# Gathering the source-ordered x rows of all 28 chunks in the W1 stage of a graph kernel

### What is the reference?

```python
def hconv(x, W, att, b, row, col):
    xw = x @ W
    logits = leaky_relu((xw @ a_i)[row] + (xw @ a_j)[col], 0.2)
    alpha = segment_softmax(logits, col, N)
    edge_feat = B_inv[:, None] * segment_sum(alpha[:, None] * xw[row], col, N)
    out = D_inv[:, None] * segment_sum(alpha[:, None] * edge_feat[col], row, N)
    return out + b

out1 = prelu(hconv(x, W1, att1, b1, row, col), a)
out1 = hconv(out1, W2, att2, b2, row, col) + x      # x is added to the rows here
x = layernorm(x + prelu(out1, a))
...
h = gelu(concat([x[src], edge_attr]) @ W1 + b1) ; m = h @ W2 + b2
x = layernorm(x + layernorm_affine(x + segment_sum(m, dst, N)))
```

### What was edited?

All 28 chunks are gathered into `x_src` in the W1 stage, through the same ring of two. The table has twice as many rows. In the W2 stage every chunk's x comes by one plain DMA from the table; only the two fix-up tiles at the end are still gathered there. The semaphores change with it.

```diff
-        x_src = dram("x_src", [EP // 2, D])
+        x_src = dram("x_src", [EP, D])
...
     def gather(self, gp):
-        n = C // 2
+        n = C
...
-                t = (2 * k + 1) * G + g
+                t = k * G + g
...
-        x_in, x_loaded = [sem(f"x_in{n}") for n in range(G)], sem("x_loaded")
+        x_loaded, x_fixed = [sem(f"x_loaded{n}") for n in range(2)], sem("x_fixed")
...
-                    for arrived in (x_in[0:n], [x_loaded])[slot]:
-                        pe.wait_ge(arrived, pair * 16 + 16)
+                    if n == G:
+                        pe.wait_ge(x_loaded[slot], pair * 16 + 16)
+                    else:
+                        pe.wait_ge(x_fixed, 16 * FIXED)
...
             for c in range(C + 4):
                 if c <= C:
                     wait(gp, added, c - 1)
...
-                    elif c % 2 == 0:
-                        gather(c)
                     else:
-                        gp.dma_start(xs[1][:, :, :], table[:, c // 2, :, :]).then_inc(x_loaded, 16)
+                        gp.dma_start(xs[c % 2][:, :, :], table[:, c, :, :]).then_inc(x_loaded[c % 2], 16)
                 if c >= 4:
                     scattered_chunk(gp, scattered, z_free, c - 4)
                 if 3 <= c < C + 3:
                     scatter_chunk(gp, B, "s_scatter", result, done, scattered, c - 3)
```

More of the change, by code:

```diff
@@ L2164, in _ @@
         def _(gp):
[L2165 to L2173, removed]
+            table = B["x_src"].rearrange("(p c g) d -> p c g d", c=C, g=G)
             for c in range(C + 4):
@@ L2178, in _ @@
                         for a in range(FIXED):
-                            wait(gp, x_in[a], 16 * (c // 2))
                             gp.indirect_dma_start(out=xs[0][0:TH, a, :], out_offset=None, in_=B["x"],
                                                   in_offset=bass.IndirectOffsetOnAxis(ap=B["fix_x"][0:TH, a:a + 1], axis=0))\
-                              .then_inc(x_in[a], 16)
-                    elif c % 2 == 0:
-                        gather(c)
+                              .then_inc(x_fixed, 16)
                     else:
-                        gp.dma_start(xs[1][:, :, :], table[:, c // 2, :, :]).then_inc(x_loaded, 16)
+                        gp.dma_start(xs[c % 2][:, :, :], table[:, c, :, :]).then_inc(x_loaded[c % 2], 16)
                 if c >= 4:
```

### What does the profiler show before the change?

One profiled execution on the slowest core, in us unless ns is written; L12 is line 12 of the kernel. 1 busy time (PEld: TensorE's weight loads), 2 busy tenths in 40 slices (PEclk: granted clock), 3 DMA queues, 4 the chain that ended last, 5 costly groups with the idle time before them and its releaser, 6 DMA issues. The chain is left out here.

```text
span 3768.3 us, 40353 instructions
## 1 busy us (share of the span) xinstructions
PE 1378.1 (37%) x4314; PEld 807.1 (21%) x4314; DVE 2845.9 (76%) x13000; ACT 1807.9 (48%) x7178; POOL 2343.7 (62%) x2412
## 2 busy tenths in 40 slices
PE   0011210003544635555500553777772441222231
PEld 0000100001223522222200221554451110222220
DVE  7875663645987968999978896766764888777875
ACT  0001223104872218888730784766764883354553
POOL 7756764766774537777710775456655772477776
PEclk9996555556777867777755775777775555555555
DMA  2213331024545634444303553344433441333332
GB/s 59 64 46 101 124 119 20 1 101 132 153 134 161 193 95 120 130 131 130 114 15 151 143 151 113 113 123 138 120 113 93 149 155 55 53 73 77 72 72 47
DMA packets 210231, 391.48 MB, mean 104 GB/s; under 512 B 52155, under 2 KB 133233, under 8 KB 208318
## 3 DMA queue, kind: packets, MB, share of 16 engines
q1 hardware_dynamic: 130270, 241.94, 19.0%
q0 software_dynamic: 77952, 140.46, 16.7%
q10 hardware_dynamic: 1888, 7.89, 0.6%
HBM read 216.57 MB, written 176.55 MB: 104 GB/s over the span
## 5 line engine op out<-in xcount | busy, mean ns | idle before, releaser
L1383 POOL DMA_INDIRECT big<-sums,s_dstart_i x392 | 376.5, 961 | 270.0 <-issue 138.3
L2208 POOL DMA_INDIRECT out_rows<-g_result,s_scatter x196 | 202.3, 1032 | 169.4 <-DVE g_result L1998 107.3
L2515 POOL DMA_INDIRECT v_y<-mixed,dst_start_i x196 | 188.5, 961 | 155.0 <-POOLq L970 89.7
L906 POOL DMA_INDIRECT gd_ring<-in_x,dst_gather x196 | 186.0, 949 | 99.1 <-issue 58.2
L2208 POOL DMA_INDIRECT out_rows<-v_result,d_scatter x196 | 196.9, 1005 | 77.0 <-issue 57.3
L1318 POOL DMA_INDIRECT back<-record,edge_of x196 | 191.6, 977 | 84.9 <-issue 54.9
L2250 POOL DMA_INDIRECT big<-mixed_m,src_start_i x196 | 188.7, 963 | 73.9 <-issue 59.4
L612 POOL DMA_INDIRECT big<-in_x,src_gather x196 | 190.8, 974 | 67.4 <-issue 61.2
L1072 POOL DMA_INDIRECT big<-hidden,src_start_i x196 | 188.0, 959 | 66.9 <-issue 57.3
L1075 POOL DMA_INDIRECT aj<-hidden_aj,dst_start_i x196 | 188.6, 962 | 59.8 <-issue 59.5
L1018 DVE TENSOR_TENSOR_SCAN big<-psum,big 128x99 f32<-128x99 f32 x780 | 198.9, 339 | 24.4 <-ACT big L992 24.3
(11 more groups left out here) (601 smaller groups left out, 6897.8 us busy)
## 6 DMA issues: line engine op xcount, KB each, us to landing
sums<-big SPq DMA_DIRECT2D x14, 1848.0 KB
zc_x<-in_x SPq DMA_DIRECT2D x38, 625.0 KB
out_rows<-zc_result SPq DMA_DIRECT2D x38, 625.0 KB
zn_x<-in_x SPq DMA_DIRECT2D x36, 625.0 KB
out_rows<-zn_result SPq DMA_DIRECT2D x36, 625.0 KB
hidden<-h_hid SPq DMA_DIRECT2D x28, 462.0 KB
x_dst<-gd_ring SPq DMA_DIRECT2D x28, 448.0 KB, 2.6
hr_keys<-sorted_keys SPq DMA_DIRECT2D x28, 448.0 KB
```

Of the source, the lines that this page charges most:

```text
L906: gp.indirect_dma_start(out=ring[:, t % RING, :], out_offset=None, in_=B["x"], in_offset=bass.IndirectOffsetOnAxis(ap=B["dst_gather"][:, t ...
L1383: gp.indirect_dma_start(out=big[:, t, :], out_offset=None, in_=B["sums"][layer], in_offset=bass.IndirectOffsetOnAxis(ap=B["s_dstart_i"][:, ...
L2208: gp.indirect_dma_start(out=B["out"], out_offset=bass.IndirectOffsetOnAxis(ap=B[name][:, t:t + 1], axis=0), in_=result[c % 2][:, g, :], in ...
L2515: gp.indirect_dma_start(out=ys[c % 2][:, g, :], out_offset=None, in_=B["mixed"], in_offset=bass.IndirectOffsetOnAxis(ap=B["dst_start_i"][: ...
```

### What were the times without the change?

| what | before |
|---|---|
| time, median of 3 runs | 3764.25 us |
| profiled execution, time | 3770.03 us |
| profiled execution, span | 3768.3 us |
| VectorE (DVE) busy | 2845.9 us, 76% |
| GpSimd (POOL) busy | 2343.7 us, 62% |
| ScalarE (ACT) busy | 1807.9 us, 48% |
| TensorE (PE) busy | 1378.1 us, 37% |
| mean granted TensorE clock, share of full speed | 0.672 |

### What was predicted before the run?

Two sums decide: GpSimd's gathers, with little slack, lengthen W1 by 133 us; plain loads end W2's waits for rows, gaining 100 us. 3764 + 133 - 100 is about 3796 us, between 3774 and 3825.

### Did it help?

Slower: a run takes 1.0% more time than it did.

The changed kernel takes 3805.73 us (median of 4 runs, 3792.69 to 3811.47) where the kernel before takes 3764.36 us (4 runs, 3762.95 to 3766.64). The ratio is 1.0104, 95% interval 1.0075 to 1.0134: slower by about 41 us. The traced execution of the changed kernel took 3792.69 us, the fastest of its runs, and that of the kernel before 3770.03 us, longer than the four runs above, so the two traces show only 22.7 us of the difference in span (3791.0 less 3768.3).

What follows compares the result with a forecast made beforehand.

Steps and rivals of the forecast that it cites:

- GpSimd's gather chain outlasts VectorE's work: W1 stage: VectorE sets the end near 1372 us; GpSimd's 44.18 us idle holds only 44 us of fourteen more chunks.
- forecast as 133 us: W1 stage: fourteen more chunks cost 168 to 186 us, 44 fit the idle time, so the stage ends about 133 us later.
- Fourteen chunks: W1 stage: the added gather chunks on GpSimd at 12 to 13.3 us each, 168 to 186 us in all.
- The parts named for a chunk: W1 gather: 12.8 us, as seven gathers of 0.95 us, 0.31 us between them, near 3 us waiting for the store.
- the W2 stage alternates: W2 stage: even chunks wait for rows gathered behind seven scatters; steps of 21.8 and 13.7 us; plain loads bring rows in time.
- A pair of chunks: W2 stage: with plain loads a pair takes near 27.4 us, not 35.5, about 105 us over 13 pairs.
- The start of the stage: W2 stage: some 8 us gained at the start, besides the gain over the pairs.
- forecast as 100 us: W2 stage: gain of about 105 us over 13 pairs and some 8 us at the start, taken as 100 us.
- The count of pairs: W2 stage: 13 pairs of chunks were counted for the gain of about 105 us.
- The caution: W2 stage: TensorE's clock was low in part of each pair, so the steady pace may be nearer 14.5 us.
- the way to the other side: Both stages at their best, 125 us lost and 125 regained, about 3764 us; chance of within 0.2% 0.08, faster 0.05.

### Why was the prediction right?

The forecast was slower by about 32 us, 3796 us, between 3774 and 3825; two sets of runs measured 41.4 us and 30.2 us. The main cause of the slower time is the W1 stage: with the gathers of all 28 chunks put there and the W2 stage left as it was, the kernel took 3896.73 us against 3771.3 us, 125.4 us more. With the plain loads put into the W2 stage and the W1 stage left as it was (so that the even chunks' own rows are never fetched), it took 3682.01 us, 89.3 us less. Together that is 36 us more, 6 us above the second set, which ran together with these kernels, and 5 us below the first; the changed kernel's own runs spread by 12 to 19 us, so no third effect stands out.

- That GpSimd's gather chain outlasts VectorE's work and fixes the end of the W1 stage: right. Before, GpSimd had 44 us to spare ahead of the stage's last scatters. The moved work was about 166 us of its program: 97.2 us more of gather instructions (199.1 less 101.9), 25.9 us more between them, 36.1 us more of waiting for stores (76.9 less 40.8) and 14 more stores of 0.59 us, less 0.9 us at the last store. Some 41 us of that found room, because the scatters now start 3.16 us behind the last store; 125 us did not. With four ring buffers in place of two the 76.9 us of store waits vanished and the kernel took 3744.05 us, 57.4 us less than the changed kernel, which shows the chain at work.
- The size of that, forecast as 133 us: a little high. Fourteen chunks were put at 177 us in the middle and took 166; one was put at 12 us once the products had stopped, and took 11.6 us (1365.01 to 1376.60). The parts named for a chunk (seven gathers, the gaps, near 3 us of waiting) make only 11.5 us; the 12.8 us read from the trace of the kernel before hold 0.59 us of the store and one gather of 1.46 us as well.
- That the W2 stage alternates because an even chunk's gathers stand behind seven scatters, and that plain loads make all chunks alike: right in the main. A pair of chunks was forecast at 27.4 us and took 27.5 us where the stage ran undisturbed, in place of 35.5 us. The start of the stage was put at 8 us, and the first add came 15.8 us behind the first load in place of 24.3 us.
- The size of that, forecast as 100 us: a little high. The traced stage won 93 us, and the kernel with the plain loads alone won 89.3 us in the median. The forecast was 105 us over 13 pairs and 8 us at the start, taken down by 13 us to 100 because TensorE's clock might keep the steady pace nearer 14.5 than 13.7 us. The count of pairs was wrong: the trace before has twelve slow steps and not 13, which is 8 us less. The caution was right, in size too: from the third add to the last of a full chunk (2496.18 to 2851.33, 25 steps) the pace is 14.2 us, in all about 13 us more than 25 steps of 13.7 us. It came otherwise than forecast, not as an even pace but as four long steps, and that its size fits is luck.

Each of these four steps has a mean granted clock of 0.80 (windows of the changed kernel, from add to add; the clock is the last figure but two); the other steps from the third add on have 0.87 to 1.00.

```profile
2660.78:2678.06 17.28, 12.77 (x57) 8.72 (x56) 12.33 (x57) 12.84 (x49) 10.28 (x10) 0.80 0.55 159
2691.78:2708.51 16.73, 12.43 (x54) 8.38 (x53) 12.31 (x56) 12.83 (x49) 9.55 (x10) 0.80 0.57 163
2722.19:2739.11 16.92, 12.77 (x58) 8.73 (x57) 12.35 (x57) 12.84 (x49) 9.04 (x10) 0.80 0.58 166
2807.63:2823.84 16.21, 12.21 (x53) 8.43 (x53) 12.73 (x57) 12.73 (x49) 8.28 (x9) 0.80 0.64 182
```

In the step of 16.7 us TensorE waited 2.48 us for ScalarE and 1.82 us for x, with 1.83 us of products between, and then ran at 0.51; in the step of 13.7 us at 2766.49 it waited 2.00 and 1.52 us around the same products and stayed at 1.00 (the changed kernel, PE alone):

```profile
2770.04 1.83 PE L2051 MATMUL psum<-m1s,g_y_flipped 128*128 128x128 f32 x14 [2.00 <-ACT g_y_flipped L2078]
2773.39 1.12 PE L2063 MATMUL psum<-g_x,ident 128*128 128x512 f32 x2 [1.52 <-DMA g_x<-x_src]
```

At the lower clock the products between x and the add took 6.18 us, and 3.35 us at the full one; that is 2.8 of the 3.0 us by which the step of 16.7 us is longer. What makes the rows come later is shown in part. Where three of the four steps lie (2653 to 2729 us), GpSimd waits 4.4 to 5.4 us for the last chunk's scatters to land before it issues the next, and each load of x comes behind these scatters in its program; the fourth has its load in time, issued at 2807.30 ahead of the add at 2807.63. None of this was isolated by a run. The timeline of the changed kernel, POOL alone, around the step of 16.7 us:

```profile
2691.81 0.98 POOL L2199 DMA_INDIRECT out_rows<-g_result,s_scatter  x1 [0.30 <-DMA out_rows<-g_result,s_scatter]
2692.78 0.60 POOL L2177 DMA_DIRECT2D g_x<-x_src  x1
2698.70 1.13 POOL L2199 DMA_INDIRECT out_rows<-g_result,s_scatter  x1 [5.32 <-DMA out_rows<-g_result,s_scatter]
```

The seventh scatter of a chunk is issued at 2691.81 us and the load of x behind it, 1.0 us after the add at 2691.78; in the step of 13.7 us it is issued at 2766.02, 0.5 us ahead of the add. Then GpSimd idles for 5.32 us until the scatters have landed. The clock of the W2 stage as a whole is read from the windows, first of the kernel before, then of the changed kernel:

```profile
2360.00:2830.00 470.00, 346.81 (x1533) 231.82 (x1531) 332.28 (x1484) 341.14 (x1282) 278.98 (x281) 0.78 0.42 123
```

```profile
2470.00:2860.00 390.00, 299.82 (x1547) 213.25 (x1547) 336.95 (x1515) 344.31 (x1300) 208.43 (x207) 0.91 0.52 151
```

The mean clock rose from 0.78 to 0.91 of full speed, and nearly the same products took PE 299.82 us of busy time in place of 346.81.

The loss and the gain were both put too high, by 8 and 7 us, so the errors cancelled and the sum came out better than its terms; that is luck. Of the way to the other side that the forecast named, 125 us lost and 125 regained, the loss came as said, and the W2 stage gave back 93 us. The spread between runs was not in the forecast: 12 to 19 us for the changed kernel, 13.9 us with the plain loads alone and 17.7 us with four ring buffers, against 4 to 8 us for the kernel before and 2.6 us with the added gathers alone. So it comes with the plain loads in the W2 stage. What gives one execution more long steps than another stays open, since each kernel with these loads was traced in its quickest run.

### What carries over to other kernels?

Before work is moved into a stage where an engine "has time", compare the slack with the whole chain that moves: here 44 us of slack met 166 us of gathers, stores and waits, and the remainder went to the end of the kernel in full: 125 us in the stage, 125.4 us in the time with these gathers alone. The gain at the other end is bounded as well, by the next engines in line: at 13.7 us a chunk VectorE and ScalarE were each busy for 25.2 of the 27.4 us of two chunks, so little was left to win beyond that. When a moved chain is too long, look first at the waits within it that are only buffers: two more ring buffers were worth 57 us and turned a loss of 30 us into a gain of 27 us.

### What did the runs show of the hardware?

A gather of 128 rows occupied GpSimd for 0.94 us with 0.30 us to the next when PE, DVE and ACT did nothing, and single ones took up to 2.04 us beside the products. The data came later: from issue to landing the 98 gathers in the W1 stage of the kernel before took 2.4 to 5.2 us, 3.2 in the median. The Trainium skill, page "Perfetto Trace Analysis", section "DMA Instruction — SWDGE (GPSIMD)", says that the recorded end of such an instruction is the end of writing its descriptors and not that of the transfer; the trace agrees. The store of a ring buffer, 448 KB, landed 4.2 us after its issue in the median while the products ran (3.0 to 5.8, kernel before) and 2.8 us (2.8 to 3.3) from 1380 to 1495 us of the changed kernel, where PE, DVE and ACT did nothing. Two stretches of the changed kernel show both levels of the granted TensorE clock: 0.50, which is 1.2 GHz, from 1380 to 1480 us, where TensorE did nothing, and 1.00, which is 2.4 GHz, from 2762.2 to 2817 us of the W2 stage, where it was busy for 19.47 of each 27.40 us (windows of the changed kernel):

```profile
2762.20:2789.60 27.40, 19.47 (x114) 13.43 (x113) 25.16 (x113) 25.26 (x97) 16.19 (x16) 1.00 0.58 165
2789.60:2817.00 27.40, 19.47 (x114) 13.56 (x114) 25.15 (x113) 25.25 (x97) 16.19 (x16) 1.00 0.59 164
```

TensorE at its full level is idle for 8 of 27 us there and is not what sets the pace; VectorE and ScalarE, each busy for about 25.2 of 27.4 us, leave little room, and which of the two sets it is not shown.
